# Two attentions and two expert layers on eight cores: the first attention's transposes are issued ahead of the scores

### Which function is being tuned?

```python
qkv = jnp.einsum('bsh,oh->bso', x, w_qkv)
q, k, v = jnp.split(qkv, [H * D, (H + HKV) * D], axis=-1)
...
q = _layernorm(q, qn_g, qn_b)
k = _layernorm(k, kn_g, kn_b)
q = q * cos + _rotate_half(q) * sin
k = k * cos + _rotate_half(k) * sin
...
scores = jnp.einsum('bhqd,bhkd->bhqk', q, k) / jnp.sqrt(jnp.float32(D))
scores = jnp.where(causal, -jnp.inf, scores)
weights = jax.nn.softmax(scores, axis=-1)
attn = jnp.einsum('bhqk,bhkd->bhqd', weights, v)
...
return jnp.einsum('bsd,od->bso', attn, w_o)
```

### What was edited?

In TensorE's loop over the steps of the first attention, `turn(s - LAG)` is called before `score(s)` and no longer after it. The other engines' loops, the order of the bank fills and the semaphore counts stay as they are.

```diff
             for s in range(FIRST, END):
                 if s in UP_EARLY:
                     up_early(UP_EARLY.index(s))
+                if 0 <= s - LAG < S_:
+                    turn(s - LAG)
                 if 0 <= s < S_:
                     score(s)
-                if 0 <= s - LAG < S_:
-                    turn(s - LAG)
                 if s in LATE_MUL:
                     project(*LATE_MUL[s])
                 if s - LAG - 1 in ends:
                     values(ends[s - LAG - 1])
```

### Where does the old version spend its time?

The page is one execution under the profiler, slowest core; times in us unless marked ns, Lnnn a source line. Parts: engine busy times, 40 slices in busy tenths (PEclk is TensorE's granted clock), DMA queues, the critical chain, the costliest instruction groups (busy, mean ns, idle before and its releaser), DMA issues. The chain is left out here.

```text
span 554.5 us, 10444 instructions; the slowest of 8 cores (550.4 to 554.5 us)
## 1 busy us (share of the span) xinstructions
PE 504.2 (91%) x3492; PEld 446.7 (81%) x3492; DVE 398.4 (72%) x1008; ACT 333.2 (60%) x810; POOL 259.1 (47%) x279
## 2 busy tenths in 40 slices
PE   2888989999999799997989999999999997799995
PEld 1766879889888688886878888999999996476774
DVE  4886688576886686986787454988999895476452
ACT  2575776574885685885775445657676662044453
POOL 1237393052384564654543001867666772224451
PEclk9998999999999999998999999988999999799999
DMA  5660100300302403000002310999778730000000
GB/s 160 168 193 31 39 1 2 96 1 1 95 2 54 157 1 89 9 1 0 2 1 83 107 39 19 311 322 261 239 245 241 237 103 1 1 0 2 1 1 17
DMA packets 24600, 46.24 MB, mean 83 GB/s; under 512 B 3666, under 2 KB 17388, under 8 KB 24548
## 3 DMA queue, kind: packets, MB, share of 16 engines
q1 hardware_dynamic: 24548, 45.58, 27.8%
HBM read 45.35 MB, written 0.22 MB: 82 GB/s over the span
## 5 line engine op out<-in xcount | busy, mean ns | idle before, releaser
L2045 POOL TENSOR_TENSOR e_gl<-e_gf,e_gh 128x212 fp32r<-128x212 f32 x56 | 47.2, 845 | 77.7 <-ACT e_gh L1918 77.3
L814 ACT ACTIVATE l_pr<-l_pr,l_nm 120x964 f32<-120x964 f32 (+4 forms) x56 | 56.0, 1000 | 26.5 <-DVE l_nm L988 26.4
L988 DVE CUSTOM_DVE_ANT_0 l_pr<-g_banks,g_mask 120x964 f32<-120x964 f32 (+3 forms) x48 | 55.2, 1151 | 16.3 <-PE g_banks L67 15.9
L65 PE MATMUL l_psO<-l_pth,l_vh 128*128 128x240 f32 (+1 forms) x192 | 57.0, 297 | 0.5 <-DVE l_ptl L994 0.5
L67 PE MATMUL g_banks<-e_xth,e_ulo 128*128 128x212 f32 x200 | 56.3, 281 | 0.0
L66 PE MATMUL g_banks<-e_xtl,e_uhi 128*128 128x212 f32 x200 | 56.2, 281 | 0.0
L65 PE MATMUL g_banks<-e_xth,e_uhi 128*128 128x212 f32 x200 | 56.0, 280 | 0.0
L822 ACT ACTIVATE l_pth<-l_psP 128x480 fp32r<-128x480 f32 (+2 forms) x78 | 39.2, 539 | 25.1 <-PE l_psP L635 25.0
L66 PE MATMUL l_psO<-l_ptl,l_vh 128*128 128x240 f32 (+1 forms) x192 | 53.3, 278 | 0.0
L67 PE MATMUL l_psO<-l_pth,l_vl 128*128 128x240 f32 (+1 forms) x192 | 53.2, 277 | 0.0
L65 PE MATMUL g_banks<-l_kh,l_qh 128*120 128x512 f32 (+4 forms) x104 | 42.9, 413 | 11.3 <-DVE l_nm L988 11.1
(11 more groups left out here) (304 smaller groups left out, 1621.3 us busy)
## 6 DMA issues: line engine op xcount, KB each, us to landing
g_w_raw<-in_w_experts SPq DMA_DIRECT2D x28, 768.0 KB, 6.6
c_w_raw<-in_w_experts SPq DMA_DIRECT2D x8, 384.0 KB, 8.8
c_raw<-in_w_qkv_c SPq DMA_DIRECT2D x8, 328.0 KB, 6.5
l_wraw<-in_w_qkv_b SPq DMA_DIRECT2D x4, 512.0 KB, 4.1
l_woraw<-in_w_o_b SPq DMA_DIRECT2D x4, 512.0 KB, 5.2
l_wraw<-in_w_qkv_a SPq DMA_DIRECT2D x4, 512.0 KB, 6.6
l_woraw<-in_w_o_a SPq DMA_DIRECT2D x4, 512.0 KB, 5.5
c_lr<-in_lora SPq DMA_DIRECT2D x12, 112.0 KB, 6.2
```

What stands on the lines that cost most here:

```text
L65: pe.matmul(out, wh, xh, start=start, stop=False)
L814: act.activation(x, x, ACT.Exp, scale=-1.0, bias=nm[0:r, c:c + 1], accum_out=rs[0:r, s:s + 1]).then_inc(probs, 1)
L988: dve.tensor_tensor_reduce(out=pr[0:r, s % NPR, 0:n], in0=psS[0:r, 0:n], in1=m, scale=-1.0, scalar=BIG, op0=ALU.add, op1=ALU.min, accum_ou ...
L2045: pool.tensor_tensor(gl[:, n % G4, :], gf[:, n % G4, :], gh[:, n % G4, :].bitcast(F32), ALU.subtract).then_inc(g_lo, 1)
```

### What were the times without the change?

| what | value |
|---|---|
| time, median of 3 runs (lowest to highest) | 556.15 us (555.34 to 556.34) |
| profiled execution's own time / its span on the slowest core | 556.35 / 554.5 us |
| TensorE matmul busy | 504.2 us (91%) |
| TensorE weight load busy | 446.7 us (81%) |
| VectorE busy | 398.4 us (72%) |
| ScalarE busy | 333.2 us (60%) |
| GpSimd busy | 259.1 us (47%) |
| transposes of the first attention, L635 | 290 into the tile psP, 94 into its bank in the tile g_banks |
| first and last mask of a first-attention tile (start) | 42.5 us, 323.6 us |
| TensorE matmul busy from 80 to 120, 160 to 200, 240 to 280 us | 39.14, 36.28, 34.64 us of 40 |

### What did the forecast say?

TensorE was taken to bound the first attention, waiting 11.1 us for masks; 6.9 us of that was the most fillable, about half was taken away, leaving 3 us gained: 553 us, range 549.8 to 557.5 us.

### Did it help?

Run time went up by 0.92%.

The kernel got slower. The comparison rests on two executions of the changed kernel, 560.54 and 561.60 us, against 555.34, 556.15 and 556.34 us of the kernel before: ratio 1.0092, 95% interval 1.006 to 1.0124, about 5 us. (Over all four executions of the changed kernel the median is 578.66 us, since in two of them four cores had a mean granted clock of only 0.85 to 0.94; these two are left out.)

What follows compares the result with a forecast made beforehand.

Steps and rivals of the forecast that it cites:

- That the transposes can run while TensorE waits for the mask: First attention, 56 steps: the older tile's turning, 0.98 us for a wide tile, fills TensorE's mask waits, 11.1 us in 11.
- 6.9 us as the bound: First attention: most the filled mask waits could gain, 8.6 - 1.2 - 0.5 us, after leaving out the unfillable 2.46 us.
- The longest wait: TensorE's mask wait of 2.21 us in the first attention, claimed to be filled by 0.98 us at most.
- That a wait comes back one step later where VectorE was waiting for the score: First attention: there the turning moves in ahead of the score and the wait returns one step later; no separate size.
- The bank waits: Transposes' four banks: second batch often needs one freed by VectorE's low parts; perhaps half a microsecond in some ten steps.
- the sum: First attention's gain: 6.9 us bound, about half taken away for bank waits and waits that only move, 3 us left.
- The other side: First attention: bank wait and later score chain score, mask and low parts; 559 us; slower by over 0.2%: 0.27.
- light steps: Steps of the first attention that the counter-case has losing up to the 1.22 us of the two low parts.

### Why was the prediction wrong?

It forecast 553 us, 3 us faster; the kernel took about 561 us, 5 us slower, outside the range of 549.8 to 557.5 us. Below, the turning is the transposing of the tile two steps older, a mask and the low parts are VectorE's work, and the attention stage is the time from its first to its last mask.

**The main cause.** With a tile's transposes ahead of the score, the score ends later. At some steps VectorE was idle waiting for the score already, at others it came to it only shortly after it was ready; so its mask and the low parts behind it move with the score, and TensorE then stands at the next step for one of them. VectorE's idle time before masks rose from 15.9 to 28.0 us. On the trace of core 0 TensorE's waits in the stage grew from 10.4 to 14.9 us: waits for a mask fell by 5.2 us, waits for a bank came to 7.5 us where there were none, those of the products with the values grew by 1.9 us and others by 0.3 us. The stage grew from 280.1 to 284.8 us in the median of the cores.

The loss sits in two places. One is the first three steps of a group of seven. From the first mask of the second group to the first of the fifth, three groups, the kernel before took 109.81 us and the changed one 112.55 us; with only the first three steps of a group changed it was 112.62 us, with only the last four 109.62 us. The other is the end of the stage, the last two groups, where no projections of a next group are left to do (the last one ended at 263.6 us before, on core 0). There the last four steps alone cost it, 58.99 us against 57.39 us before and 58.91 us with all changed, while the first three alone took 57.31 us. That the missing projections are the reason there was not tried by itself.

**That the transposes can run while TensorE waits for the mask: right, but less was filled than it counted, and it is worth little.** The prediction gave 6.9 us as the bound. The waits for a mask behind the start of the stage fell from 8.6 to 3.4 us, but 1.39 us of these 5.2 us only became waits for a bank at the same steps, so 3.8 us were filled. The longest wait, counted as filled by 0.98 us, stayed 2.10 of 2.21 us: the tile to be transposed there is a front tile, one transpose of 0.28 us. And a filled wait is not a gain by itself. With the transposes put ahead only at the front tiles' steps, where most of these waits stood, TensorE stood 0.45 us at the products with the values in return for 0.73 us filled, and the whole stage became 1.7 us shorter in the median (278.4 us). The time of executions with no core under a mean clock of 0.965 did not separate from the kernel before (552.52 to 555.84 against 552.70 to 555.80 us).

**That a wait comes back one step later where VectorE was waiting for the score: the step that failed.** The prediction named this case, booked it as neutral, and left out the steps where VectorE came to the score only shortly after it was ready; 5.8 us of the 9.1 us by which its waits for a score grew on core 0 stand at steps where it had not waited before. The case isn't neutral. In the kernel before, 0.98 us of turning and 0.60 us of head transposes behind a group's second score hid that score's mask from TensorE. Put ahead of the score, the turning delays the mask (by 1.28 us at 117 us) and no longer hides it. The next turning could hide it instead, but its second batch needs the bank that the low part behind this same mask frees.

**The bank waits: seen, but sized too small.** Half a microsecond at some ten steps was forecast, 5 us, against 7.5 us in eight waits measured, seven of them 1.0 to 1.2 us long. The bank is one link, not the cause: with the old order at the third steps only, the waits for a bank of 1.0 us there became waits for the mask of 0.85 to 0.90 us, and the three groups took 112.08 us, only 0.47 us less than in the changed kernel. With only the first batch ahead and the second behind the score, both vanish and the three groups take 109.98 us, 0.17 us from the kernel before (the last two groups 57.91 us against 57.39 us): 0.57 us of transposes then delay the mask and a batch of the older tile still covers it.

That transposes hold back the score behind them is visible at 119.56 us on core 3 of the changed kernel: the second batch waits 1.04 us, and the score starts at 119.85 us, though the mask that it needs was done at 118.81 us. The Trainium skill, page "TensorE: Matmul & The Clock Gate", section "Step-by-step: what each phase is for", says that only weight loads are pulled ahead and matmuls stay in program order. The trace agrees: no score matmul passed the waiting transposes.

**The products with the values: not in the sum.** They wait for the last low part of their tiles. Those waits rose from 0.5 us in one to 2.4 us in six on core 0.

**The other side.** The prediction's strongest counter-case was this chain of score, mask and low parts, at 559 us, with a chance of 0.27. The mechanism was right. It was placed in "light steps" alone and judged the less likely; in fact it also acts at the group's first three steps, where projections follow.

**What stays open.** In the profiled executions the experts took 118.0 us after and 121.8 us before (medians of the cores), at a granted clock of 1.00 against 0.90 from 345 to 400 us, so the measured 5 us are smaller than the stage's loss on the slowest core (6.6 us). Whether the later start of the experts had to do with it was not tried; the six variants all read 1.00 in that window, including one whose stage was 1.7 us shorter than before.

How often cores had a mean clock under 0.965 also differed between kernels on one chip: in 21 of 25 executions of the kernel before, in all ten with only the first batch ahead, in one of ten with only the front tiles' steps changed. Whether the order of the transposes brings this about was not tried, and if it does, the time depends on it by more than on the stage. Nor do the stage lengths explain the whole time of two variants, against 552.77 to 555.54 us before on their chip: with the last four steps changed 557.17 to 558.80 us for a stage 0.5 us longer, with the first three 562.06 and 563.33 us for one 3.5 us longer (medians of the cores). A fifth bank for the transposes was not tried.

### What carries over to other kernels?

Before filling one engine's wait with work from behind an instruction, look at who is idle waiting for that instruction: if its consumer was already waiting, or gets to it only shortly after it is ready, the move delays the consumer and also removes the work that covered the consumer's latency. Count the filled wait, the delay of the consumer and the next wait on the same loop together, step by step over the pattern's period. And when a wait vanishes under one semaphore's name, look for it at the same place under another's before calling the first one the cause.

### What did the runs show of the hardware that was not expected?

The granted clock differed between executions in stretches that the change doesn't touch. It was 0.90 or 0.91 on all cores of the profiled execution before, from 345 to 400 us, and 1.00 in every other profile; a 212-column expert product took 303 ns there against 273 ns (L66, core 0, 380 to 390 us), and the experts' products 121.8 against 118.0 us. With the first batch alone ahead, six of eight cores read 0.80 or 0.81 from 475 us to the end, and that tail took 95 to 96 us; the two other cores, on the same die as two of the six, read 0.94 and 0.99 and took 87 to 90 us. Either one moves the time of a kernel by as much as the change did, so a stage's own length, between two instructions of the trace and on all cores, was the better measure here: the entries of the table for steps 29 to 41 and 42 to 55 agree over 8 cores within 0.15 us.
